# ScalarE issues the transfer of the transposed maxima, the landmarks' result moves ahead of the latent's statistics, and two score chunks move in front of batch 0's landmark result

### What is the reference?

```python
xn = _layernorm(x, axis=-1)
x = x + _L0_attn_ref(xn, ...) + _L0_ffn_ref(xn, ...)

# _L0_attn_ref: 64 landmarks of 4 tokens each
q = softmax(hidden @ Wq + bq); k = softmax(hidden @ Wk + bk); v = hidden @ Wv + bv
k_landmarks = k.reshape(B, 64, S // 64, D).mean(axis=2)
mid = (k_landmarks @ k.T) @ (k * v)
output = (q @ k_landmarks.T) @ mid

# _L0_ffn_ref: latent attention with 16 heads of 8, then one of 4 experts for each token
latent = layernorm(x @ Wdkv.T, ln_g, ln_b)
q, k, v = x @ Wq.T, latent @ Wuk.T, latent @ Wuv.T      # q and k rotated by position
attn = softmax(causal(q @ k.T / sqrt(8)))
x = x + (attn @ v) @ Wo.T
top = argmax(x_normed @ gate_w.T + gate_b)
x = x + (relu(x_normed @ W1[top].T + b1[top]) @ W2[top].T + b2[top])
```

### Which lines change?

ScalarE's list now holds, behind its copy to `mT`, the DMA that sends `mT` into `qst`; this DMA leaves SyncE's list. SyncE gets three waits in its place. VectorE computes the landmarks' result before the latent's statistics, and takes the maximum (1, 1) before it aggregates them. TensorE computes batch 0's first two score chunks inside the prologue.

```diff
@@ SyncE
             def load_x(b, i):
+                sp.wait_ge(l0_ready, past(2 * (b - 4) + 2))
                 sp.dma_start(x_in[i][:, :, :], ...)
...
                 sp.wait_ge(exp_filled, past(12 * (b - 2) + 6 * (g + 1)))
+                sp.wait_ge(max_filled, past(12 * (b - 1) + 6 * g + 1))
...
-            def spread_m(b, p, g):
-                sp.wait_ge(mT_ready, 2 * b + g + 1)
-                sp.dma_start(qst[p][STACK:ROWS, g * HG * S:(g + 1) * HG * S], mT[g][:, :]).then_inc(m_spread[g], 16)
-
             def step(s, r):
-                if there(s - 1):
-                    spread_m(s - 1, (r - 1) % 2, 1)
...
                 if there(s + 1):
                     stack_qk(s + 1, (r + 1) % 2, 0)
-                if there(s):
-                    spread_m(s, r % 2, 0)
-                if there(s + 1):
                     stack_qk(s + 1, (r + 1) % 2, 1)
@@ ScalarE
+            def maxima(b, p, g):
+
+                act.wait_ge(m_spread[g], 16 * b)
+                evac(b, mT_filled, mT_ready, mT[g][:, :], m1h[0:PARTS * HG * T, 0:P], 2, g)
+                act.wait_ge(mT_ready, 2 * b + g + 1)
+
+                act.wait_ge(max_read, 12 * b + 6 * g + 6)
+                act.dma_start(qst[p][STACK:ROWS, g * HG * S:(g + 1) * HG * S], mT[g][:, :]).then_inc(m_spread[g], 16)
...
                 early_exp(4)
                 if there(A):
-                    evac(A, mT_filled, mT_ready, mT[1][:, :], m1h[0:PARTS * HG * T, 0:P], 2, 1)
+                    maxima(A, a_, 1)
...
                 late_exp(4)
                 if there(M):
-                    evac(M, mT_filled, mT_ready, mT[0][:, :], m1h[0:PARTS * HG * T, 0:P], 2, 0)
+                    maxima(M, m_, 0)
@@ VectorE
                 if there(W):
                     place(W, w)
+                if there(G):
+                    landmark_out(G, g_, (r + 1) % 4)
                 if there(F_):
                     stats(qy[f][:, :, D:D + L], ybn[f], ybn_ready, projB_ready, 3 * F_ + 1)
                     dve.wait_ge(ybn_ready, 2 * F_ + 2)
+                reduce(1, 1)
+                if there(F_):
                     aggregate(ybn[f], ymv[f], ymv_ready)
                     latent_base(F_, f)
-                if there(G):
-                    landmark_out(G, g_, (r + 1) % 4)
-                reduce(1, 1)
@@ TensorE
-                chunk = lambda g, c: max_chunk(M, m_, g, c) if there(M) else None
+                chunk = lambda g, c: max_chunk(M, m_, g, c) if there(M) and (M, g) + (c // 2,) != (0, 0, 0) else None
...
             mid_(0, 0)
+            max_chunk(0, 0, 0, 0)
             l0_(0, 0)
             latT_(1, 1)
+            max_chunk(0, 0, 0, 1)
             for s in range(LAST):
                 step(s, s % 4)
```

More of the change, by code:

```diff
@@ L674, in step @@
                 F_, G, M, A, O = s + 2, s + 1, s, s - 1, s - 2
-                f, g_, o_ = r % 2, (r + 1) % 2, r % 2
+                f, g_, m_, a_, o_ = r % 2, (r + 1) % 2, r % 2, (r + 1) % 2, r % 2
                 early_exp = lambda c: exp_chunk(A, 0, c) if there(A) else None
```

### What does the profiler show before the change?

One profiled execution on the slowest core, in us unless ns is written; L12 is line 12 of the kernel. 1 busy time (PEld: TensorE's weight loads), 2 busy tenths in 40 slices (PEclk: granted clock), 3 DMA queues, 4 the chain that ended last, 5 costly groups with the idle time before them and its releaser, 6 DMA issues.

```text
span 534.3 us, 14011 instructions
## 1 busy us (share of the span) xinstructions
PE 453.2 (85%) x4515; PEld 328.5 (61%) x4515; DVE 356.9 (67%) x1118; ACT 302.0 (57%) x882; POOL 281.8 (53%) x428
## 2 busy tenths in 40 slices
PE   1589799998999999899989998899968950999993
PEld 1247566575756566575756666576746530899993
DVE  6426765667888788778878787878647523466662
ACT  1333556565856666575756656475724621577772
POOL 4535443537556655645646654736521251377774
PEclk9999898979999999999999999989988975799998
DMA  7651332314151432505142432405050143333330
GB/s 181 137 140 42 93 96 59 112 32 137 28 151 53 113 101 73 138 27 151 52 113 65 110 96 68 128 27 142 15 150 3 31 169 85 86 100 106 97 93 20
DMA packets 42795, 48.35 MB, mean 90 GB/s; under 512 B 8961, under 2 KB 35718, under 8 KB 42220
## 3 DMA queue, kind: packets, MB, share of 16 engines
q1 hardware_dynamic: 38492, 40.29, 28.7%
q0 software_dynamic: 2656, 6.31, 3.7%
q10 hardware_dynamic: 1584, 0.95, 0.6%
HBM read 31.78 MB, written 15.55 MB: 89 GB/s over the span
## 4 chain that ended last, share of the span: by engine, by line
PE 44%; DMA 20%; SPq 10%; POOL 8%; DVE 8%; issue 6%; ACT 2%; POOLq 0%; DVEq 0%; ACTq 0%
PE ps_max L1163 12%; DMA qst<-mT 10%; PE ps_exp L1163 10%; PE m L1163 8%; PE ps_pv L1163 7%; DMA k_parts<-part 6%; POOL part L443 6%; SPq L373 3%; SPq L371 3%; DVE xn L851 2%; DVE res L920 2%; SPq L356 1%; PE m L1278 1%; DMA by_expert<-rows,slot_u 1%; DMA by_expert<-pad_row 1%
## 5 line engine op out<-in xcount | busy, mean ns | idle before, releaser
L887 DVE TENSOR_REDUCE nmax<-ps_max 128x2 f32<-128x512 f32 (+1 forms) x192 | 131.6, 686 | 81.2 <-PE ps_max L1163 80.5
L651 ACT ACTIVATE prob<-ps_exp 128x512 f32<-128x512 f32 x192 | 114.0, 595 | 90.5 <-PE ps_exp L1163 86.8
L1163 PE MATMUL ps_exp<-qst,kst 128*128 128x128 bf16 (+1 forms) x768 | 79.1, 227 | 22.5 <-DMA qst<-mT 22.4
L1163 PE MATMUL ps_max<-kst,qst 128*128 128x128 bf16 (+1 forms) x768 | 81.0, 231 | 0.1
L1163 PEld LDWEIGHTS ps_exp<-qst,kst 128*128 128x128 bf16 (+1 forms) x768 | 58.4, 102 | 29.1 <-DMA qst<-mT 25.6
L1163 PE MATMUL ps_pv<-prob,vals 128*32 128x128 f32 (+1 forms) x1024 | 69.5, 345 | 0.0
L1163 PEld LDWEIGHTS ps_max<-kst,qst 128*128 128x128 bf16 (+1 forms) x768 | 58.4, 106 | 14.1 <-issue 7.1
L443 POOL TENSOR_TENSOR ra<-kraw,rope_c 128x256 f32<-128x256 f32 x16 | 11.6, 727 | 82.8 <-ACT kraw L606 82.8
L1163 PE MATMUL ps_max<-mask,ident 128*128 128x150 bf16 (+1 forms) x192 | 50.9, 265 | 0.0
L1163 PE MATMUL ps_exp<-mask,ident 128*128 128x150 bf16 (+1 forms) x192 | 49.9, 260 | 0.0
L519 POOL DMA_INDIRECT by_expert<-rows,slot_u x32 | 32.4, 1011 | 26.3 <-DVE slot_u L969 20.8
(11 more groups left out here) (172 smaller groups left out, 1033.2 us busy)
## 6 DMA issues: line engine op xcount, KB each, us to landing
qst<-q_parts SPq DMA_DIRECT2D x96, 96.0 KB
kst<-k_parts SPq DMA_DIRECT2D x96, 96.0 KB
tile_in<-by_expert SPq DMA_DIRECT2D x35, 128.5 KB, 2.1
q_parts<-part SPq DMA_DIRECT2D x16, 192.0 KB, 2.1
k_parts<-part SPq DMA_DIRECT2D x16, 192.0 KB, 2.3
x_in<-in_x SPq DMA_DIRECT2D x16, 128.0 KB, 3.5
q_parts<-part SPq DMA_DIRECT2D x16, 128.0 KB, 2.1
prob<-in_w SPq DMA_DIRECT2D x2, 1024.0 KB, 5.4
```

Of the source, the lines that this page charges most:

```text
L651: act.activation(dst, src, ACT.Exp).then_inc(exp_ready, 1)
L887: dve.tensor_reduce(dst, src, axis=AX.X, op=ALU.max, negate=True).then_inc(max_read, 1)
L1163: return pe.matmul(o_, lhsT, rhs, start=start, stop=stop)
```

### How long did it take before?

| what | value |
|---|---|
| time, median of three runs | 534.43 us |
| the profiled execution's own time | 536.08 us |
| its span in the trace | 534.3 us |
| TensorE matmuls busy | 453.2 us, 85% |
| VectorE busy | 356.9 us, 67% |
| ScalarE busy | 302.0 us, 57% |
| GpSimd busy | 281.8 us, 53% |
| chain that ended last: TensorE | 44% |
| chain that ended last: DMA `qst<-mT` | 10% |
| chain that ended last: DMA `k_parts<-part` | 6% |
| chain that ended last: issues on SyncE's queue | 10% |

### Faster or slower?

The kernel now needs 4.3% less time.

The changed kernel took 509.69 us (median of four runs, 508.93 to 515.66) against 535.19 us for the kernel before (528.98 to 536.0): ratio 0.957, 95% interval 0.947 to 0.968. Its traced span is 507.2 us, before 534.3 us. The traced execution of the kernel before was one of its longer ones (536.08 us); where TensorE's clock is compared, a second kernel with the same time stands beside it.

What follows compares the result with a forecast made beforehand. TensorE was taken as nearly full in the pipelined steps (busy 21.58 of 23.00 us at clock 1.00), the rest mostly one wait. 534.4 - 26.6 (22.4 + 4.2) + 5 = 513 us, range 506 to 525.

Steps and rivals of the forecast that it cites:

- The wait for the maxima was to vanish, 22.4 us: First exponential chunk of each batch: TensorE's 22.4 us in 16 waits for the maxima's transfer should vanish.
- the 3.25 us of one step: From the transfer's issue to the chunk: the same 3.2 us assumed, landing near 200.6 us, before TensorE asks at 201.13.
- The 4.2 us before the transpose were to go too: TensorE's wait before the maxima's transpose: the landmark result ahead of the statistics removes most of 4.2 us.
- Waits coming back and a lower clock were to cost 5 us: Small waits returning, and less clock granted to a fuller TensorE: 5 us taken off the gain.
- 26.6 less the 5 us: Whole gain: upper bound 22.4 + 4.2 = 26.6 us, less 5 us for returning waits and a lower clock.
- ScalarE's 0.7 us of issue, mostly slack: ScalarE: issuing occupies it some 0.7 us twice a step, mostly slack as it is busy 14.87 of 23.00 us.
- The early chunks counted as nothing: Prologue: batch 0's two early score chunks on TensorE were counted as no gain.
- The rival, a clock of 0.91 in every step: TensorE's steps: each of some 15 lengthens by about 2 us, time about 533 us; chance of within 2%: 0.17.

### Why was the prediction right in its time, and which of its steps were not?

**The main cause.** The maxima's transfer stood behind the next batch's seven stacking transfers (those of one group of heads into `qst` and `kst`) on SyncE's list, which runs in strict order, though it was ready 1.2 us earlier. That closed a loop from one batch to the next, and TensorE waited 22.4 us at its seam. The changed kernel issues it at once: with only this move the kernel took 515.4 us, and about 19 us of the gain were there. That it is the place in the list and not the engine that issues is shown by a kernel which left the transfer on SyncE and put it after four of the seven stacking transfers: 499.8 us, TensorE's wait for the maxima 1.4 us and for the stacked rows 1.4 us. On the same list but ahead of all seven, the wait for the maxima was 1.4 us too, but 23.1 us of waiting for the stacked rows took its place, and the time was 526.2 us. Both ends of the list were wrong here, and a place between them was right. Of the 27.1 us between the two traces, the shorter wait for the maxima is 14.1; another 13.6 us are less busy time of the matmuls, whose cause is not shown.

On this the Trainium skill bears, "Trainium Kernel Development and Optimization", Key Constraints: transfers issued from SyncE, ScalarE and GpSimd run on the same 16 DMA engines and interleave, and issuing from several engines saves only issue time. The traces agree in so far as a second queue brought no faster transfer: from ScalarE's own queue the chunk that waited for it came 3.80 us after the issue in one step (213.97 to 217.77 us), and from the middle of SyncE's queue it had landed within 3.20 us (207.33 to 210.53 us).

**The wait for the maxima was to vanish, 22.4 us: mis-sized.** It fell to 8.3 us, so the term measured 14.1 us. Half of what is left is one wait of 4.1 us in the prologue, where batch 0's chunk came 5.3 us after the issue; the other eleven are 0.2 to 0.8 us each. The step that failed is the time from issue to chunk. The prediction took the 3.25 us of one step of the kernel before, but there it was 3.13 to 4.43 us from the third batch to the last but one, 3.5 in the middle. In the changed kernel TensorE is ready some 3.3 to 3.7 us after the issue in the steps, and in eight of the twelve waits the chunk came 3.75 to 4.02 us after it. With 3.25 us the step shown would have had no wait: 213.97 + 3.25 = 217.22 us, and TensorE was ready at 217.49 us (217.77 less 0.28 us of waiting). The stacking that is issued at the same time plays a part: with it held back until the copy to `mT` was done, the waits for the maxima were 4.7 us and not 8.3, though 2.0 of these 3.6 us lay in the prologue.

**The 4.2 us before the transpose were to go too: the wait did, the time of it not by itself.** It fell to 0.6 us. With VectorE's reordering alone the kernel took 535.9 us, ratio 1.000 (0.994 to 1.006), and the wait for the maxima grew from 22.4 to 25.8 us. Only where the loop is open can this term count; there the time without it and without the early chunks was 515.4 us against 509.7. How much of these 5.7 us is the reordering isn't settled: with reordering and no early chunks it was 507.4 us, 0.939 to 0.968 of the time before, and this interval overlaps those of both (0.961 to 0.977, and 0.947 to 0.968).

**Waits coming back and a lower clock were to cost 5 us: wrong in sign for the clock.** TensorE's clock in the steps rose, from 0.96 and 0.98 of the full 2.4 GHz in two long stretches to 1.00 in both, and the same 4515 matmuls were busy 13.6 us less. The lower of its two levels, 1.2 GHz, nearly vanished from the steps. Of the 13.6 us, 10.5 lie between the first exponential chunk and the last wait for the maxima, where the clock was 0.91, 0.99 and 0.93 in three stretches and became 0.96, 1.00 and 1.00; 0.9 us lie in the expert tiles, and 2.1 us ahead of the first exponential chunk, where the clock fell from 1.00 to 0.85, so not all of it is clock. The size is uncertain too. Of the kernel before, one execution took 529.4 us at a mean clock of 0.950 and another 536.3 us at 0.931; the traced one, 536.1 us at 0.941, is among the long ones; the medians differ by 25.5 us, the traced spans by 27.1.

In the prologue the clock went the other way: 0.77 between 42 and 84 us, before the change 0.93. No cause is shown for that. The kernel with the move alone had 0.82 there without early chunks, and the changed kernel with the stacking held back had 0.92 with them.

So the forecast of 513 us met the measured 509.7 partly by luck, with two errors of opposite sign. Waits brought 14.1 us (17.7 less, and 3.6 of new waiting) where 26.6 less the 5 us, so 21.6, were counted on, and 13.6 us of busy time weren't seen coming. That fewer stalls are what gave the clock back was not shown: the kernel with 23.1 us of waiting for stacked rows had a clock of 1.00 and 0.99 in the same stretches, and 444.6 us of busy time.

**ScalarE's 0.7 us of issue, mostly slack: not shown free.** ScalarE's next copy waited behind it, 10.6 us in 13 waits, which no longer happens with the transfer on SyncE. The kernel with the transfer in the middle of SyncE's stacking was 9.9 us faster than the changed one, but this also holds the faster landing and an earlier start of the exponentials (57.2 against 62.1 us), and no run takes them apart.

**The early chunks counted as nothing.** That stands so far as it can be told: 509.7 us with them, 507.4 us without (0.939 to 0.968 of the time before, against 0.947 to 0.968 with them). They did add the wait of 3.6 us for stacked rows in the prologue. The late first exponential chunk of the changed kernel isn't their doing: it came 5.3 us after the first transfer of the maxima was issued, the kernel with the move alone had 5.1 us there without early chunks, and two other kernels with the same early chunks started it at 57.2 and 56.8 us.

**The rival, a clock of 0.91 in every step, with its 533 us:** the clock was 0.96 in the first three steps and 1.00 after them. Its sum was off as well: 534.4 - 26.6 and 15 steps of 2 us more give 538 us, not 533.

### What carries over to other kernels?

Where a wait ends on a transfer, compare the time when its data was ready with the time of its issue, and read what stands between them on the issuing list. Then move the transfer to where its data is ready, and check the next transfer behind it in the same way: when two chains share a list, either end of it can be the wrong place, as here. A second issuing engine gave the freedom of place here, but not a faster transfer; and a saving inside a loop that something else closes (here 4.2 us) brought nothing that could be measured while the loop was closed.

### What did the runs show of the hardware that was not expected?

Issues on SyncE's queue do not all take the same time. Most of the stacking's took about 0.36 us, but in somewhat more than half of the steps one took longer: 0.91 to 1.65 us in the kernel before, 1.06 to 1.59 us in the changed kernel (1.44 us at 217.36 us), up to 2.01 us with the transfer ahead of the stacking on SyncE. What holds these issues up isn't shown. Ahead of a transfer that is waited for, the delay stands in the chain, as the 2.01 us do there.

The chunk that waited for the maxima came 3.75 to 4.02 us behind the issue in most waiting steps of the changed kernel and 2.31 us behind it in the last batch, where no stacking runs beside it and the transfer itself was followed for 2.26 us:

```profile
395.54 2.26 DMA qst<-mT
```

That line is of the changed kernel's chain, start us and us. In the kernel before it was 2.27 us there and 3.13 to 4.43 us in the steps. So a 12 KB transfer took about 1.6 us longer in those steps; that the stacking's traffic is the reason is likely, but no run shows it alone.
